# The sixteen mask pieces of the first column chunk, moved behind the last token tile

## What was changed

`masks_of` says how many mask pieces of chunk 0 follow a token tile. It now gives all 16 to the last tile. The load order and the buffer plan follow from it, and VectorE sums the pieces after the last tile's transposes instead of inside the tile loop. Work, bytes, TensorE's program and the other chunks are the same.

```diff
 def masks_of(ti):
-    return 0 if ti < 4 else 2 if 8 <= ti < 12 else 1
+    return NJ if ti == NT - 1 else 0
...
-            m = 0
             for r in range(NT):
                 moments(r)
                 if r >= 1:
                     turn(r - 1)
                 if r >= 5:
                     scores(r - 5)
-                for _ in range(masks_of(r)):
-                    mask_sum(0, m)
-                    m += 1
                 factors(r)
             turn(NT - 1)
+            for j in range(NJ):
+                mask_sum(0, j)
             scores(11)
             scores(12)
             blocks_on(0)
```

## What the kernel has to compute

```
xn   = layernorm(x)                                   # x: (8, 2048, 4096)
bm   = mask.reshape(128, 32, 128, 32).sum((1, 3)) > 0   # one flag per 32x32 block
w    = weight * (bm spread over its blocks)
out  = x + xn @ w.T + bias                            # block-sparse layer
         + xn @ W.T + b                               # dense layer
         + low-rank experts: softmax_e(q.k / sqrt(32)) weighting (xn A) B
```

## Baseline

| profiled execution before | |
|---|---|
| its own time; span of its slowest core | 1185.36 us; 1183.3 us |
| TensorE matmul busy | 1082.0 us, 91% |
| VectorE busy | 677.8 us, 57% |
| ScalarE busy, GpSimd busy | 126.8 us (11%), 247.9 us (21%) |
| mean DMA rate | 265 GB/s |
| mean duration of one mask sum (line 456) | 1211 ns |
| VectorE's idle time ahead of the mask sums | 20.6 us |

### Profiler output for the unedited kernel

How to read it: one execution, slowest core, us unless ns; L and a number is a source line. 1 busy time by engine, 2 the same in 40 slices (tenths; PEclk the granted TensorE clock), 3 DMA queues, 4 the chain that set the end, 5 groups by cost and what they waited for, 6 DMA issues and landing times.

```text
span 1183.1 us, 14908 instructions; the slowest of 8 cores (1172.4 to 1183.3 us)
## 1 busy us (share of the span) xinstructions
PE 1082.0 (91%) x4920; PEld 485.2 (41%) x4920; DVE 677.8 (57%) x767; ACT 126.8 (11%) x215; POOL 247.9 (21%) x230
## 2 busy tenths in 40 slices
PE   0469986996689999999999999999999999999998
PEld 0124432442334444444444444444444444444443
DVE  2447874565557646764766477556665665665001
ACT  3467764100000000000000000000000000000000
POOL 3112221001201222112312222121113121212122
PEclk9879997997889999999999999999999999999999
DMA  7999963798788998999799989989998899887223
GB/s 194 228 293 293 277 216 126 223 256 274 243 290 290 323 291 265 313 332 308 240 329 321 289 272 333 331 248 289 331 312 269 291 321 310 272 296 264 72 72 107
DMA packets 106268, 313.60 MB, mean 265 GB/s; under 512 B 12112, under 2 KB 13264, under 8 KB 106192
## 3 DMA queue, kind: packets, MB, share of 16 engines
q1 hardware_dynamic: 64800, 234.98, 61.6%
q10 hardware_dynamic: 37008, 67.19, 16.3%
q0 software_dynamic: 4384, 10.49, 5.7%
HBM read 285.34 MB, written 33.55 MB: 270 GB/s over the span
## 4 chain that ended last, share of the span: by engine, by line
PE 79%; DMA 11%; DVE 3%; issue 2%; ACT 2%; POOL 1%; SPq 1%; POOLq 0%; DVEq 0%; ACTq 0%
PE PS L628 70%; PE PS L582 4%; DMA XN<-xs 3%; DMA STG<-xs 2%; DMA STG<-mask 2%; PE PS L638 2%; DMA STG<-wf 2%; PE PS L598 1%; ACT WH L335 1%; DMA R<-xr 1%; DVE MS L456 1%; SPq L239 1%; ACT WH L339 1%; DMA out<-R 1%; DVE WR L488 1%
## 5 line engine op out<-in xcount | busy, mean ns | idle before, releaser
L628 PE MATMUL PS<-WR,XN 128*128 128x512 bf16 x4096 | 912.0, 380 | 13.9 <-DVE WR L488 11.4
L628 PEld LDWEIGHTS PS<-WR,XN 128*128 128x128 bf16 x4096 | 401.1, 98 | 501.6 <-issue 24.3
L318 POOL TENSOR_TENSOR R<-R 128x512 f32<-128x512 f32 x128 | 184.0, 1438 | 686.8 <-DMA R<-xr 686.8
L495 DVE TENSOR_TENSOR R<-PS,R 128x512 f32<-128x512 f32 x128 | 88.2, 689 | 290.3 <-PE PS L638 199.2
L488 DVE TENSOR_TENSOR WR<-STG 128x1024 bf16<-128x1024 f32 x128 | 173.1, 1352 | 77.1 <-DMA STG<-wf 62.2
L475 DVE TENSOR_TENSOR STG<-STG,BME 128x1024 f32<-128x1024 f32 x128 | 168.9, 1319 | 19.2 <-DMA STG<-wa 17.2
L456 DVE TENSOR_REDUCE MS<-STG 128x16 bf16<-128x1024 int32 x128 | 149.8, 1211 | 20.6 <-DMA STG<-mask 20.3
L582 PE MATMUL PS<-WR,XN 128*128 128x512 bf16 x512 | 128.6, 414 | 4.3 <-DMA WR<-wqk 4.3
L582 PEld LDWEIGHTS PS<-WR,XN 128*128 128x128 bf16 x512 | 53.6, 107 | 72.8 <-issue 24.5
L569 PE MATMUL PS<-SMALL,qm_sb 128*128 128x8 f32 x32 | 7.2, 298 | 64.2 <-ACT WH L339 39.0
L638 PE MATMUL PS<-R,WH 128*128 128x512 bf16 x128 | 48.8, 381 | 0.0
(11 more groups left out here) (45 smaller groups left out, 202.3 us busy)
## 6 DMA issues: line engine op xcount, KB each, us to landing
STG<-mask SPq DMA_DIRECT2D x128, 512.0 KB, 7.7
STG<-wa SPq DMA_DIRECT2D x128, 512.0 KB, 7.4
STG<-wf SPq DMA_DIRECT2D x128, 512.0 KB, 6.2
R<-xr ACTq DMA_DIRECT2D x128, 256.0 KB, 7.3
out<-R ACTq DMA_DIRECT2D x128, 256.0 KB, 6.4
XN<-xs SPq DMA_DIRECT2D x36, 512.0 KB, 10.1
STG<-xs SPq DMA_DIRECT2D x28, 512.0 KB, 8.8
WR<-wqk POOLq DMA_DIRECT2D x8, 512.0 KB, 25.3
```

Source lines behind the costliest of these rows:

```text
L318: g.tensor_tensor(xres(j), xres(j), bias_c(c), op=ALU.add)\
L495: v.tensor_tensor(xres(j), bank(j % 7), xres(j), op=ALU.add)\
L628: return t.matmul(bank(j % 7), xn[:, ti, u % NJ, two, :], wc[:, u % RING, two, :], start=(u % NJ == 0 and two == 0), stop=False)
```

## A guess before measuring

The first chunk's last weight, its mix beginning at 283.54 us, was taken to set the end, TensorE being nearly always busy afterwards. Loss 24 less gain 22, about +2 us, plus 1 us for waiting and clock, gave 1188 us, range 1176 to 1200.

## Timing with the edit

Slower: a run takes 1.6% more time than it did.

The kernel became slower: 1205.36 us (median, 1198.60 to 1208.24) against 1185.33 us (1182.86 to 1187.06) for the kernel before on the same chip, a ratio of 1.0163 with a 95% interval of 1.0104 to 1.0222, or 12 to 26 us. The forecast was 1188 us, in a range of 1176 to 1200. A fourth run of the kernel before took 1297.08 us in the slower state of the chip and is left out.

A forecast was written before the change was run, and what follows sets the result against it.

The forecast's parts named there:

- The loss: Behind the token stage, late mask pieces pass before the first weight: net 19 to 28 us lost, estimated at 24.
- the first term: Fifteen mask pieces ahead of the first weight, at 1.8 to 2.3 us each: 27 to 35 us.
- The gain: In the token stage, late tiles run faster without masks, so it ends about 22 us sooner (16 to 26).
- Five tiles: Tiles up to the last joining at 200.32, said to take 72.8 us; without masks some 51 us.
- a row of 11.99 us for a mask piece: Inside the late token tiles, VectorE was said to wait 11.99 us for a mask piece, a tile's factors behind it.
- the last tile: End of the token stage: last two tiles, having only five staging buffers, about 11 to 12 us each without masks.
- The sum: Whole kernel: loss of 24 less gain of 22, about +2 us before the 1 us added.
- The strongest way to the other side: Masks at 1.8 us a piece, five tiles at 9.4: 20 us lost, 26 won, about 1179 us; faster given 0.28.
- The 1 us for a lower clock: TensorE waits longer for the block flags and may come back at a lower clock: 1 us added.

## Afterwards

### Why the prediction was wrong

Four moments of a core are used below. The last joining is TensorE's joining of the moments of the last of 16 token tiles, which ends the token stage. The block flags are TensorE's product that turns the mask sums of a chunk into flags. The last mix is VectorE's last addition of masked and dense weight in the first chunk of output columns. The first weight is the first load request for that chunk's weights.

**The main cause.** The sixteen mask pieces were moved from a stretch where loads cost little to one where they do not. For the six tiles up to the joining of the fifth-last one TensorE takes 9.3 to 9.8 us a tile before and after alike, on all cores, and the DMA engines have room (0.83 busy with the masks, 0.38 without, from 120 to 140 us on core 0). Behind the last tile the same 8 MB pass through the one load queue with the DMA engines full (0.99 from 200 to 220 us), and the block flags need the last of them: on core 0 TensorE stood idle for 18.05 us until the last mask sum. From the last joining to the last mix the kernel took 82.6 us before and 102.9 us after (medians of the eight cores). Of these 20.3 us, 18.6 lie ahead of the flags; the way from the flags to the last mix is much the same in every run (63.8 us before, 66.2 after, 64.5 to 66.5 in the four experiments). With no masks of the first chunk at all, the whole way took 82.8 us, and the kernel 0.9974 of the time before (0.9937 to 1.0012). With the sums cut to 0.29 us each but all bytes loaded, it stayed slow (1.0118, 1.0058 to 1.0178), so the loads are the cost and not, but for 3 us at most, VectorE. With only half of each late piece loaded, the ratio was 1.0030 (0.9998 to 1.0062).

**The loss: right.** Fifteen pieces at 1.8 to 2.3 us ahead of the first weight (27 to 35 us), less an idle queue of 6 to 8 us that is filled, were to cost 19 to 28 us. They cost 20.3 us. The first weight was requested 26.7 us later after the last joining (3.5 to 30.2 us, medians), which is the low end of the first term, and 6.4 us of that were regained by the last mix. The path was told only in part: the prediction gave the longer wait for the flags 1 us beside the pieces, while the delay is already there at the flags. Flags and weights wait behind the same pieces, and no run separates the two. Stretches of 5 us of the late phase show 228 to 364 GB/s at a DMA share of 0.90 to 1.05 (195 to 225 us: 296 GB/s at 0.98). The Trainium skill, "HBM Reference", Specifications (TRN2), gives about 358 GB/s as a core's share when both cores of a pair stream; the best of these stretches agree, the mean stays below it.

**The gain: this step failed.** The token stage was to end 22 us sooner (16 to 26); it ended 6.8 us sooner. Three things were wrong in it.

First, the tiles were miscounted. "Five tiles" were said to take the 72.8 us from 127.49 to 200.32 us on core 4, the core that was read; its timeline shows six joinings of moments after 127.49:

```profile
136.89 0.36 PE L569 MATMUL PS<-SMALL,qm_sb 128*128 128x8 f32 x2 [0.30 <-ACT WH L339]
146.29 0.36 PE L569 MATMUL PS<-SMALL,qm_sb 128*128 128x8 f32 x2 [0.31 <-ACT WH L339]
160.37 0.57 PE L569 MATMUL PS<-SMALL,qm_sb 128*128 128x8 f32 x2 [4.97 <-ACT WH L339]
172.01 0.28 PE L569 MATMUL PS<-SMALL,qm_sb 128*128 128x8 f32 x2
184.04 0.36 PE L569 MATMUL PS<-SMALL,qm_sb 128*128 128x8 f32 x2 [3.02 <-ACT WH L339]
200.32 0.56 PE L569 MATMUL PS<-SMALL,qm_sb 128*128 128x8 f32 x2 [7.17 <-ACT WH L339]
```

They take 12.1 us each and not 14.6, and the first two already ran at 9.4. The same six tiles took 63.4 us on that core after the change (127.47 to 190.85): 9.4 us were to be had and not 22. With six tiles the prediction's own rates (9.4 us, and 11 to 12 for the last two) give a gain of about 12 us. The joinings at 136.89 and 146.29 had no row in the chain of waits; a chain shows what ended last, and counting repetitions in it undercounts.

Second, a row of 11.99 us for a mask piece was read as VectorE's wait. It is the time from the request of the piece to its landing; VectorE was busy for 8.58 us of it and stood idle for 2.76 us ahead of the sum:

```profile
148.53 1.22 DVE L456 TENSOR_REDUCE MS<-STG 128x16 bf16<-128x1024 int32 x1 [2.76 <-DMA STG<-mask]
```

All its waits for the sixteen pieces in the token stage come to 10.4 us on that core. The tile interval in which the wait held up TensorE was 14.1 us instead of about 9.7, so it cost some 4 us. And it was the worst core: the median of this interval over the cores was 10.4 us.

Third, the last tile was to take 11 to 12 us without masks. It took 15.3 us, against 17.0 before (medians). Its x pieces have only the five staging buffers and wait until the tile before is normalised; the masks were only a small part of that wait.

**The sum.** 20.3 - 6.8 gives 13.5 us where the prediction had 24 - 22 = 2. The last mix of the first chunk in fact came 13.6 us later, and the flags of the next chunk 13.4 us. The measured 12 to 26 us hold that. The middle of this interval, 19 us, lies some 5 us higher; whether these are real is open. The slowest core of the profiled run took 913.9 us from its last mix to the end (1204.9 - 291.0) against 899.8 for the slowest one before, while the medians over the cores are 903.8 and 899.7; no run isolated this part. It moves without late masks too: in the run with no masks of the first chunk its median was 909.0 us, 900.1 to 921.5 on the single cores.

**The strongest way to the other side,** cheap masks and a gain of 26 us, had the loss right (20 us) but asked for all the late tiles at 9.4 us, which the last tile did not reach in any run (14.6 to 15.3 us in the medians of the five changed kernels). **The 1 us for a lower clock** is not seen: the granted clock did fall to 0.50 (1.2 of 2.4 GHz) while TensorE waited for the flags with nothing to do, but TensorE had caught up before the last mixes, ahead of which it waited 3.5, 3.9 and 2.5 us for weights.

**Where the masks did cost in the kernel before** is shown by one more run: with twelve pieces left beside tiles 4 to 11 and only the four of tiles 12 to 15 put behind the last tile, the kernel took 0.9950 of the time before (0.9909 to 0.9991). Its last mix began at 274.1 us, as without any masks (274.9), against 279.3 before. The last two tile intervals together took 29.6 us before and 24.3 here, 25.0 in the changed kernel and 25.1 without masks: most of the 6.8 us gained are the pieces of the last tiles. Beside tiles 4 to 11 the pieces cost the median core nothing, but three of the eight cores of that run still lost 2.6 to 5.1 us there, and the time of the kernel is that of its slowest core. Four late pieces cost nothing, since the load queue pauses there anyway until the flags, which TensorE makes about 18 us after the last joining, behind the products of the last tiles. A limit of all these moments: the experiments ran on two chips on which the kernel before took about 1198 and 1195 us and not 1185, and the same token stage ended at 189.9 and 192.4 us in two runs, so single moments are good to 2 or 3 us; the ratios are from the same chip.

### What to carry to other kernels

Before moving loads, read at both places who sets the pace: beside a stretch where TensorE has one tile every 9.4 us twelve pieces cost the median core nothing, and in front of urgent loads in a full queue sixteen cost 20.3 us. A pause of the load queue can take as many loads as fit into it, four here, and not all sixteen. When a stage's tiles are counted from a chain of waits, check the count against the engine's own timeline, and look at more than the slowest core. A DMA row of such a chain is not an engine's wait: the engine's own idle time was 2.76 us where the row had 11.99.

### What the runs showed of the hardware

- From 200 to 215 us loads of 256 KB kept the DMA engines at 0.79 to 0.91 with 209 to 246 GB/s (core 2 of that run), where loads of 512 KB through the same five buffers kept them at 0.90 to 1.05 with 228 to 323 GB/s (core 0 of the changed kernel); half of the bytes saved 10.1 of 18.7 us.
- Removing loads from the stretch from 120 to 140 us let the DMA share fall from 0.83 to 0.38 and did not let the x loads run ahead for longer: from 100 to 180 us the load queue waited 65.1 us for GpSimd to normalise a piece and so free its buffer (core 0 of the changed kernel), and TensorE's busy time stayed at 19.40 of 20 us.
- TensorE without work from 210 us on was granted 0.70 of its clock in the next 5 us and 0.50 from 215 to 225 us; from 240 to 280 us, busy again for 18.8 and 19.1 of each 20 us, it had 1.00.
